# A transformer layer on one core: the signs of w_up transposed by DMA instead of by TensorE

## The chip, the cores and the metric

One core of a Trainium2 chip runs the whole kernel. The metric is the device time of one launch in microseconds (us), the median of several runs. TensorE (PE) multiplies matrices, VectorE (DVE), ScalarE (ACT) and GpSimd (POOL) work on elements, and SyncE (SP) issues the DMAs, both plain ones and transposing ones.

## What is computed

x is 8 x 1024 tokens of 512 channels, float32. The output is x plus two branches, both of the normalised x:

```python
xn = layernorm(x)                       # over 512 channels
# attention over the 16 heads of ONE token, head dimension 32
qkv = xn @ W_qkv + b_qkv;  q = q * SCALE;  k = softmax(k, axis=-1)
attn = einsum('bnhd,bngd->bnhg', q, k);  a = einsum('bnhg,bngd->bnhd', attn, v)
# feed-forward with ternary weights, d_ff = 2048
def ternary_linear(x, w):               # w: (out, in)
    alpha = mean(abs(w))
    w_t = sign(w) * (abs(w) > 0.5 * alpha)      # the value of w_q
    x_norm = x / (rms(x) + 1e-8)
    return einsum('bsd,fd->bsf', x_norm, w_t)
f = ternary_linear(gelu(ternary_linear(xn, w_up)), w_down)
out = x + a + f
```

## The kernel before

The 8192 tokens go through in 16 groups of 512 (four tiles of 128). A group has three parts: 12 projections (four tiles by k, q, v), 16 steps `up(s, f)` with w_up, each for 128 of the 2048 hidden units (L358 to L370), and the down phase, 128 matmuls of 512 columns with w_down (L394 to L412). Between them stand the small per-token attention matmuls, `scores` and `weigh` (L372 to L392). Each engine runs its own list in the order written; semaphores tie the lists together. Groups 1 to 15 are all alike. Group 0 is written by hand (`first_group` on each engine, L447 on TensorE, L816 on VectorE, L1006 on ScalarE, L1122 on POOL), because the weights are prepared inside it.

Preparing w_up: ScalarE sums |w_up| and |w_down| (L903 to L911; the written-out absolute values go to wuT, which serves as a scratch until then), TensorE adds the sums over the partitions (L322), and VectorE makes the thresholds (L559). w_up lies in `region` in four chunks of four row blocks. `masks_up(c)` (L569) makes two masks of chunk c, w > thr and w < -thr. `turn_weights` (L300, called from L467 to L496) turns one quarter of a chunk per n: for each of four 128 x 128 blocks a matmul with the identity and one with its negative, summed in PSUM, so that a bank holds the turned signs. `weights_out` (L921) on ScalarE copies each bank to wuT, the left operand of `up`. There are 16 such banks, in two PSUM buffers in turn.

Preparing w_down: `signs_down(c)` (L575) on VectorE makes w < -thr, and then (w > thr) - that, where w_up's masks had been; so it waits for TensorE's turns of chunk c. SP then transposes by DMA, four DMAs for each chunk, into wdT (`turn_down`, L260), which waits for all 16 turns first, because one of w_up's masks lay in wdT. `down` waits for wdT chunk by chunk in the first group (L398).

VectorE's list in the first group (L840 to L893): for each tile k, mask, sum, q, then `out_turn`, `masks_up`, v, `add_x`; then `mask(0, 3)`, `signs_down(0)`, and the parts and squares of the hidden units (`h_parts`, `h_squares`), with the other three `signs_down` among them; then the sum of squares, the gains, `final`, and the normalised x of group 1. `gelu` on ScalarE waits for the hidden parts of earlier steps (L963), and `square` and POOL's `h_add` are paced by each other in the same way. SP's list (L239 to L289): the loads, the load of the next x (L276), `turn_down`, then the stores and the transposes of group 1's x.

Of the kernel before, what the change touches and what calls it, by code (L numbers as in the profile page):

```python
# [30 lines left out]
P = 128  # L31
# [27 lines left out]
def layer_kernel(nc, x, w_qkv, b_qkv, w_up, w_down, out):  # L59
# [18 lines left out]
    with ExitStack() as ctx:  # L78
# [6 lines left out]
        def sem(name):  # L85
# [42 lines left out]
            "wqkv": ((CC, 3 * C), F32), "wup": ((FC, C), F32), "wdn": ((CC, FF), F32), "up_pos": ((FC, C), F16)})  # L128
        up_pos_at = CC * 3 * C + 2 * FC * C
        pre.update(carve(region[:, up_pos_at:], {"dn": ((4, CC, C), F16)}))  # L130
        pre["up_neg"] = wdT
# [32 lines left out]
        w_bank_names = [("tp0", "tp1")[n % 2] for n in range(16)]  # L164
# [29 lines left out]
        wt_turned = sem("wt_turned")  # L194
        wt_out = sem("wt_out")
# [35 lines left out]
        def _(sp):  # L231
# [27 lines left out]

            def turn_down():  # L260
                sp.wait_ge(wt_turned, 16)
# [6 lines left out]
            def group(s, more):  # L268
                if more:
                    if isinstance(s, int) and s == 0:  # L270
                        sp.wait_ge(proj_done, 12)
# [27 lines left out]
        def _(pe):  # L299
            def turn_weights(first, last_one):  # L300

                for n in range(first, last_one + 1):
                    chunk, quarter, bank = n // 4, n % 4, w_bank_names[n]
                    if quarter == 0:
                        pe.wait_ge(masks_ready, 2 * chunk + 2)
                    if bank in w_bank_names[:n]:
                        pe.wait_ge(wt_out, n - w_bank_names[:n][::-1].index(bank))
# [139 lines left out]
            def first_group():  # L447
# [19 lines left out]
                turn_weights(0, 1)  # L467
# [3 lines left out]
                turn_weights(2, 3)  # L471
# [4 lines left out]
                turn_weights(4, 5)  # L476
                scores(0, 2)
                project_first(3, 1, 0)
                turn_weights(6, 7)
                weigh(0, 2)  # L480
                project_first(3, 2, 2)
                turn_weights(8, 9)
# [3 lines left out]
                turned = {1: (10, 11), 2: (12, 13), 3: (14, 15)}  # L486
                for f in range(FC):
                    if f % 4 == 0:
                        pe.wait_ge(wt_out, f + 4)
# [5 lines left out]
                    if f in turned:  # L495
                        turn_weights(*turned[f])  # L496
# [405 lines left out]
        def _(act):  # L902
# [18 lines left out]
            def weights_out(first, last_one):  # L921

                for n in range(first, last_one + 1):
                    chunk, quarter = n // 4, n % 4
                    if n == 0:
                        act.wait_ge(dn_sum_done, 4)
# [242 lines left out]
```

## Time and profile before

| | us |
|---|---|
| time, median of 3 runs | 1598.17 (1596.56 to 1599.16) |
| the profiled execution: its time | 1598.8 |
| the profiled execution: its span | 1597.1 |
| TensorE busy | 1581.5 (99%) |
| VectorE busy | 1094.3 (69%) |
| ScalarE busy | 708.0 (44%) |
| GpSimd busy | 329.9 (21%) |
| group 0, until group 1's first projection | 137.92 |

The span runs from the first to the last instruction; the time of a run also holds what lies around them. In the rows below, times are counted from the start of the span. A row of a timeline gives start, duration, engine, line, operation, output and input, and in brackets how long the engine was idle before and for whom. An instruction on VectorE or ScalarE can start a little before the one ahead of it is over. Durations of matmuls are modelled, and a busy TensorE is not a TensorE at its peak. The views used here are the page, the chain of waits, the timelines of the engines, the summary of one source line, and the table of short stretches with the granted clock.

### The profile page before, as it was taken

The numbers are of one execution on the slowest core, as the hardware profiler recorded it, in microseconds if no ns is written. First come the engines' busy times: TensorE is split into PE (matmuls) and PEld (weight loads), VectorE is DVE, ScalarE is ACT, GpSimd is POOL, SyncE is SP. The second block draws the span as 40 slices with busy tenths as digits, with TensorE's granted clock in tenths as the row PEclk, the third lists the DMA queues.
The fourth block names the chain that finished last, engine by engine and source line by source line (L and its number), as shares of the span: only waits on it lengthen the run. The fifth ranks groups of instructions, "written<-read, shape, count | busy, mean of one in ns | idle before, by whom it ended". The sixth has DMA issues, their size and how long they took to land.

```text
span 1597.1 us, 50997 instructions
## 1 busy us (share of the span) xinstructions
PE 1581.5 (99%) x22928; PEld 785.2 (49%) x22928; DVE 1094.3 (69%) x1797; ACT 708.0 (44%) x865; POOL 329.9 (21%) x286
## 2 busy tenths in 40 slices
PE   8999999999999999999999999999999999999999
PEld 4544544545455454544545445454554545445454
DVE  8897757857577575766757578575775757667573
ACT  5355516345253452625435163452534526254351
POOL 2031221212212122131212212122121221312120
PEclk9999999999999999999999999999999999999999
DMA  8122020021200102011020200202002020110200
GB/s 335 31 53 54 29 54 29 2 54 29 54 28 23 58 5 54 29 45 38 2 54 29 54 28 3 53 29 54 29 22 52 12 53 29 39 44 2 54 2 28
DMA packets 94410, 66.98 MB, mean 42 GB/s; under 512 B 73584, under 2 KB 73584, under 8 KB 93680
## 3 DMA queue, kind: packets, MB, share of 16 engines
q1 hardware_dynamic: 94192, 63.72, 14.4%
q8 instruction: 180, 2.95, 0.8%
q14 instruction: 38, 0.31, 0.1%
HBM read 29.10 MB, written 16.78 MB: 29 GB/s over the span
## 4 chain that ended last, share of the span: by engine, by line
PE 93%; DVE 3%; DMA 1%; issue 1%; ACT 1%; POOL 0%; SPq 0%; DVEq 0%; ACTq 0%; POOLq 0%
PE proj L352 29%; PE ud L368 27%; PE ud L409 26%; PE sc L380 5%; PE ov L391 5%; PE proj L338 1%; DMA region<-in_L_ffn_w_down_dram 1%; DMA region<-in_L_attn_W_qkv_dram 1%; ACT wq L919 0%; DVE region L579 0%; DVE region L713 0%; POOL wq L1104 0%; DMA xT<-xs 0%; DVE region L581 0%; DVE wq L651 0%
## 5 line engine op out<-in xcount | busy, mean ns | idle before, releaser
L352 PE MATMUL proj<-wq,xT 128*128 128x512 f16 x2160 | 495.6, 379 | 1.3 <-DVE wq L556 1.3
L368 PE MATMUL ud<-xT,wuT 128*128 128x512 f16 x2048 | 475.0, 380 | 2.8 <-ACT wq L965 2.8
L409 PE MATMUL ud<-wdT,region 128*128 128x512 f16 x2048 | 452.2, 379 | 1.0 <-DMA wdT<-region 1.0
L352 PEld LDWEIGHTS proj<-wq,xT 128*128 128x128 f16 x2160 | 211.3, 98 | 256.4 <-DVE wq L556 1.8
L409 PEld LDWEIGHTS ud<-wdT,region 128*128 128x128 f16 x2048 | 197.9, 98 | 233.4 <-DMA wdT<-region 1.5
L368 PEld LDWEIGHTS ud<-xT,wuT 128*128 128x128 f16 x2048 | 193.0, 98 | 227.9 <-issue 6.0
L1104 POOL TENSOR_TENSOR region<-region 128x512 f32<-128x512 f32 x105 | 133.5, 1271 | 780.6 <-DVE region L720 780.6
L965 ACT ACTIVATE region<-ud 128x512 f32<-128x512 f32 x240 | 143.4, 597 | 320.2 <-PE ud L368 319.6
L713 DVE SCALAR_TENSOR_TENSOR region<-region 128x1024 f16<-128x1024 f32 x120 | 147.0, 1225 | 167.4 <-ACT region L980 167.4
L651 DVE SCALAR_TENSOR_TENSOR region<-proj,ln,bias 128x512 f32<-128x512 f32 x180 | 134.5, 747 | 85.4 <-PE proj L352 85.4
L765 DVE SCALAR_TENSOR_TENSOR region<-ud,hn,region 128x512 f32<-128x512 f32 x64 | 47.9, 748 | 160.9 <-PE ud L409 160.3
L937 ACT CAST xs<-xf 128x512 f16<-128x512 f32 x60 | 35.6, 616 | 255.4 <-DVE xf L645 159.5
L985 ACT ACTIVATE region<-region 128x512 f32<-128x512 f32 x60 | 37.8, 630 | 214.8 <-DVE region L662 214.8
L980 ACT ACTIVATE region<-region 128x1024 f16<-128x1024 f32 x120 | 126.8, 1057 | 4.7
L973 ACT ACTIVATE region<-region 128x1024 f32<-128x1024 f32 x120 | 125.0, 1042 | 0.0
L1094 POOL TENSOR_TENSOR region<-region,kinv 128x512 f32<-128x512 f32 x60 | 62.9, 1049 | 191.4 <-DVE kinv L670 191.4
L1089 POOL TENSOR_TENSOR xs<-xf,xs 128x512 f16<-128x512 f32 x60 | 68.7, 1157 | 110.8 <-ACT xs L937 109.8
L380 PEld LDWEIGHTS sc<-region 32*32 32x32 f32 x7680 | 70.5, 104 | 25.4 <-issue 25.4
L391 PEld LDWEIGHTS ov<-region 32*32 32x32 f32 x7680 | 70.5, 104 | 25.4 <-issue 25.4
L720 DVE TENSOR_TENSOR region<-region 128x512 f32<-128x512 f32 x120 | 79.9, 666 | 0.0
L965 ACT ACT_TABLE_LOAD x61 | 78.3, 1283 | 2.2 <-PE ud L368 1.1
L985 ACT ACT_TABLE_LOAD x60 | 77.0, 1283 | 1.1
(127 smaller groups left out, 1197.6 us busy)
## 6 DMA issues: line engine op xcount, KB each, us to landing
out_dram<-region SPq DMA_DIRECT2D x64, 256.0 KB, 2.2
x_next<-in_L_attn_x_dram SPq DMA_DIRECT2D x15, 1024.0 KB, 5.4
region<-in_L_ffn_w_up_dram SPq DMA_DIRECT2D x4, 1024.0 KB, 13.6
region<-in_L_ffn_w_down_dram SPq DMA_DIRECT2D x4, 1024.0 KB, 7.9
region<-in_L_attn_W_qkv_dram SPq DMA_DIRECT2D x3, 1024.0 KB, 9.6
x_next<-in_L_attn_x_dram SPq DMA_DIRECT2D x4, 256.0 KB, 5.6
xT<-xs SPq DMA_TRANSPOSE x60, 3.3
bias<-in_L_attn_b_qkv_dram SPq DMA_DIRECT2D x1, 768.0 KB, 7.1
```

The source lines that it names most:

```text
L352: last = pe.matmul(proj[n % 2][:], xT[:, part, c, i * P:(i + 1) * P], wq16[:, wpart, c, col * C:(col + 1) * C], start=(k == 0), stop=(k == ...
L368: last = pe.matmul(ud[f % 2][:], wuT[:, c, f * P:(f + 1) * P], xT[:, part, c, :], start=(c == 0 and part == 0), stop=(c == CC - 1 and part ...
L380: last = pe.matmul(sc[own, n], at(s, "KT")[own, i % 2, n], at(s, "QT")[own, i % 2, n], start=True, stop=True)
L391: last = pe.matmul(ov[own, n], at(s, "af")[own, i % 2, n], at(s, "VT")[own, i % 2, n], start=True, stop=True)
L409: last = pe.matmul(ud[i % 2][:], hT[:, part, f, i * P:(i + 1) * P], wdT[:, f, :], start=(f == 0 and part == 0), stop=(f == FC - 1 and part ...
L651: dve.scalar_tensor_tensor(out=dst, in0=proj[n % 2][:], scalar=gain[:, i:i + 1], in1=bias[:, col], op0=ALU.mult, op1=ALU.add).then_inc(pro ...
L713: dve.scalar_tensor_tensor(out=dst[1], in0=hp, scalar=H_SCALE, in1=dst[0], op0=ALU.mult, op1=ALU.subtract).then_inc(hlo_ready, 1)
L965: act.activation(at(s, "hf")[:, p % 2, (f % 2) * GT:(f % 2 + 1) * GT], ud[f % 2][:], ACT.Gelu, scale=1.0 / X_SCALE).then_inc(gelu_done, 1)
L973: act.activation(at(s, "hsq").rearrange("p a b -> p (a b)"), at(s, "hf")[:, p % 2], ACT.Square).then_inc(hsq_ready, 1)
L980: act.activation(hT[:, 0, 2 * p:2 * p + 2].rearrange("p a b -> p (a b)"), at(s, "hf")[:, p % 2], ACT.Copy, scale=H_SCALE).then_inc(hhi_rea ...
L985: act.activation(at(s, "kr"), at(s, "kr"), ACT.Exp).then_inc(ke_ready, 1)
L1104: pool.tensor_tensor(at(s, "hacc"), at(s, "hpart")[:, 0] if p == 1 else at(s, "hacc"), at(s, "hpart")[:, p % 2], ALU.add).then_inc(hacc_re ...
```

## The change

The signs of w_up are made and turned in the way of w_down's. `signs_up(c)` makes one tensor of signs per chunk with two VectorE instructions. SP issues 16 DMA transposes, one for each block of 128 hidden units, straight into wuT, ahead of the load of the next x and of `turn_down`. `turn_weights` and `weights_out` go. The masks no longer use wdT, so `turn_down` doesn't wait for the turns. `up` waits for the four transposes of its chunk, and so does `signs_down(c)`, whose output lies where the signs of w_up's chunk c lay.

```diff
+            def turn_up():
+                sp.wait_ge(dn_sum_done, 4)
+                for f in range(FC):
+                    if f % 4 == 0:
+                        sp.wait_ge(masks_ready, f // 4 + 1)
+                    sp.dma_start_transpose(wuT[:, :, f * P:(f + 1) * P], pre["up"][:, f]).then_inc(wuT_in[f // 4], 16)
+
             def turn_down():
-                sp.wait_ge(wt_turned, 16)
...
                     if isinstance(s, int) and s == 0:
+                        turn_up()
                         sp.wait_ge(proj_done, 12)
                         sp.wait_ge(xlo_ready, 4)
...
-            def turn_weights(first, last_one):
...
-                    for m in range(4):
-                        for k in range(2):
-                            src = pre[("up_pos", "up_neg")[k]][:, 4 * chunk + m, quarter * P:(quarter + 1) * P]
-                            last = pe.matmul(flat[bank][:, m * P:(m + 1) * P], src,
-                                             (ident, minus_ident)[k][:], start=(k == 0), stop=(k == 1))
-                    last.then_inc(wt_turned, 1)
...
                 for f in range(FC):
                     if f % 4 == 0:
-                        pe.wait_ge(wt_out, f + 4)
+                        pe.wait_ge(wuT_in[f // 4], 64)
                     up(0, f)
...
-                    if f in turned:
-                        turn_weights(*turned[f])
...
-                w, pos, neg = (pre[name][:, 4 * c:4 * c + 4] for name in ("wup", "up_pos", "up_neg"))
-                dve.tensor_scalar(pos, w, thr[:, 0:1], None, ALU.is_gt).then_inc(masks_ready, 1)
-                dve.tensor_scalar(neg, w, nthr[:, 0:1], None, ALU.is_lt).then_inc(masks_ready, 1)
+            def signs_up(c):
+
+                w, signs = pre["wup"][:, 4 * c:4 * c + 4], pre["up"][:, 4 * c:4 * c + 4]
+                dve.tensor_scalar(signs, w, nthr[:, 0:1], None, ALU.is_lt).then_inc(up_step, 1)
+                dve.wait_ge(up_step, c + 1)
+                dve.scalar_tensor_tensor(out=signs, in0=w, scalar=thr[:, 0:1], in1=signs,
+                                         op0=ALU.is_gt, op1=ALU.subtract).then_inc(masks_ready, 1)
...
-                dve.wait_ge(wt_turned, 4 * c + 4)
+                dve.wait_ge(wuT_in[c], 64)
...
-            def weights_out(first, last_one):
...
-                    act.copy(wuT[:, quarter, chunk * 4 * P:(chunk + 1) * 4 * P], bank).then_inc(wt_out, 1)
```

The calls of `turn_weights` and `weights_out` in `first_group` go with them; `masks_up` becomes `signs_up` in the same places.

## Rows read from the trace of the kernel before

**Rows 1.** The page: busy time; chain by engine; DMA issues.

```profile
PE 1581.5 (99%) x22928; PEld 785.2 (49%) x22928; DVE 1094.3 (69%) x1797; ACT 708.0 (44%) x865; POOL 329.9 (21%) x286
...
PE 93%; DVE 3%; DMA 1%; issue 1%; ACT 1%; POOL 0%; SPq 0%; DVEq 0%; ACTq 0%; POOLq 0%
...
x_next<-in_L_attn_x_dram SPq DMA_DIRECT2D x15, 1024.0 KB, 5.4
```

**Rows 2.** Timeline of TensorE: start, us, engine, line, operation, [idle before].

```profile
63.07 3.70 PE L338 MATMUL proj<-region,x_next 128*128 128x512 f32 x8
67.96 0.23 PE L311 MATMUL tp<-ident,region 128*128 128x128 f16 x1 [1.19 <-DVE wdT L573]
...
89.69 7.07 PE L368 MATMUL ud<-xT,wuT 128*128 128x512 f16 x32 [0.62 <-ACT wq L965]
98.95 8.75 PE L368 MATMUL ud<-xT,wuT 128*128 128x512 f16 x32 [2.19 <-ACT wq L965]
...
113.88 2.76 PE L409 MATMUL ud<-wdT,region 128*128 128x512 f16 x12 [0.98 <-DMA wdT<-region]
...
137.92 2.76 PE L352 MATMUL proj<-wq,xT 128*128 128x512 f16 x12 [1.29 <-DVE wq L556]
```

**Rows 3.** The chain of waits, 30 to 140 us: start, us, what.

```profile
67.96 1.07 PE tp L311 x16
```

**Rows 4.** Timeline of VectorE, 46 to 79 us.

```profile
46.54 0.69 DVE L668 TENSOR_REDUCE ksum<-wq 128x16 f32<-128x512 f32 x1 [3.46 <-ACT wq L985]
...
50.70 1.25 DVE L572 TENSOR_SCALAR region<-region,cst 128x2048 f16<-128x2048 f32 x1
51.85 1.28 DVE L573 TENSOR_SCALAR wdT<-region,cst 128x2048 f16<-128x2048 f32 x1
53.05 0.75 DVE L651 SCALAR_TENSOR_TENSOR wq<-proj,ln,bias 128x512 f32<-128x512 f32 x1
...
71.74 1.28 DVE L573 TENSOR_SCALAR wdT<-region,cst 128x2048 f16<-128x2048 f32 x1
74.62 0.69 DVE L705 TENSOR_TENSOR wq<-sc,same_token 128x512 f32<-128x512 f32 x1 [1.60 <-PE sc L380]
75.23 1.28 DVE L579 TENSOR_SCALAR region<-region,cst 128x2048 f16<-128x2048 f32 x1
...
78.81 1.22 DVE L713 SCALAR_TENSOR_TENSOR region<-wq,region 128x1024 f16<-128x1024 f32 x1
```

**Rows 5.** ScalarE's copies, line 929: ns min/median/max, first and last start.

```profile
L929 ACT CAST wuT<-tp x16: 565/586/599, 44.9 to 84.3; 128x512 f16<-128x512 f32 x16
```

**Rows 6.** Timeline of ScalarE, 44 to 46 us.

```profile
44.90 1.07 ACT L929 CAST wuT<-tp 128x512 f16<-128x512 f32 x2
45.86 0.64 ACT L985 ACTIVATE wq<-wq 128x512 f32<-128x512 f32 x1
```

**Rows 7.** Line 572, first pass of masks_up.

```profile
L572 DVE TENSOR_SCALAR region<-region,cst x4: 1244/1249/1278, 34.2 to 70.6; 128x2048 f16<-128x2048 f32 x4
```

**Rows 8.** Line 581, second pass of signs_down.

```profile
L581 DVE SCALAR_TENSOR_TENSOR region<-region,cst x4: 2352/2796/3241, 76.5 to 104.3; 128x2048 f16<-128x2048 f32 x4
```

**Rows 9.** Timeline of POOL, 103 us, beside the last of these passes.

```profile
103.22 2.18 POOL L1104 TENSOR_TENSOR wq<-wq 128x512 f32<-128x512 f32 x1 [1.83 <-DVE wq L720]
```

**Rows 10.** Line 265, w_down's transposes: ns of issue, and landing.

```profile
L265 SPq DMA_TRANSPOSE wdT<-region x16: 1190/1267/2478, 82.2 to 111.4; - x16
...
DMA to landing us min/median/max: 2.3/2.4/4.3
```

**Rows 11.** Timeline of SP's queue, 60 to 115 us.

```profile
66.80 0.38 SPq L276 DMA_DIRECT2D x_next<-in_L_attn_x_dram  x1
82.17 30.52 SPq L265 DMA_TRANSPOSE wdT<-region  x16
```

**Rows 12.** Line 590, VectorE's first reads of the next x.

```profile
L590 DVE BATCH_NORM_STATS2 stats<-x_next x4: 670/678/683, 112.3 to 115.8; 128x6 f32<-128x512 f32 x4
```

**Rows 13.** Stretches: us, busy by engine (x), PEclk, DMA share, GB/s.

```profile
100.00:102.00 2.00, 2.00 (x6) 0.73 (x5) 1.59 (x1) 1.34 (x3) 1.26 (x1) 0.50 0.29 66
```

More of the change, by code:

```diff
@@ L193, in layer_kernel @@
         wdT_in = [sem(f"wdT_in{c}") for c in range(CC)]
-        wt_turned = sem("wt_turned")
-        wt_out = sem("wt_out")
+        wuT_in = [sem(f"wuT_in{c}") for c in range(4)]
+        up_step = sem("up_step")
         x_loaded = sem("x_loaded")
@@ L299, in _ @@
         def _(pe):
-            def turn_weights(first, last_one):
[L302 to L307, printed above, removed]
-                    for m in range(4):
-                        for k in range(2):
-                            src = pre[("up_pos", "up_neg")[k]][:, 4 * chunk + m, quarter * P:(quarter + 1) * P]
-                            last = pe.matmul(flat[bank][:, m * P:(m + 1) * P], src,
-                                             (ident, minus_ident)[k][:], start=(k == 0), stop=(k == 1))
-                    last.then_inc(wt_turned, 1)
             def turn_x(i):
@@ L466, in first_group @@
                 project_first(2, 0, 1)
-                turn_weights(0, 1)
                 scores(0, 1)
@@ L470, in first_group @@
                 weight_sums(1)
-                turn_weights(2, 3)
                 weigh(0, 1)
@@ L567, in threshold @@
                 dve.wait_ge(pre_thr, 3 * n + 3)
-            def masks_up(c):
-                w, pos, neg = (pre[name][:, 4 * c:4 * c + 4] for name in ("wup", "up_pos", "up_neg"))
-                dve.tensor_scalar(pos, w, thr[:, 0:1], None, ALU.is_gt).then_inc(masks_ready, 1)
-                dve.tensor_scalar(neg, w, nthr[:, 0:1], None, ALU.is_lt).then_inc(masks_ready, 1)
+            def signs_up(c):
[4 more added lines that the diff above has]
+                                         op0=ALU.is_gt, op1=ALU.subtract).then_inc(masks_ready, 1)
             def signs_down(c):
                 w, signs = pre["wdn"][:, :, c * C:(c + 1) * C], pre["dn"][:, c]
-                dve.wait_ge(wt_turned, 4 * c + 4)
+                dve.wait_ge(wuT_in[c], 64)
                 dve.tensor_scalar(signs, w, nthr[:, 1:2], None, ALU.is_lt).then_inc(dn_step, 1)
@@ L851, in first_group @@
                     out_turn(0, n - 1)
-                    masks_up(n - 1)
+                    signs_up(n - 1)
                     v_first(0, n)
@@ L857, in first_group @@
                         weight_max(2, 2)
-                masks_up(3)
+                signs_up(3)
                 mask(0, 3)
@@ L919, in weight_hi @@
                 act.activation(wq16[:, 0, :, own], pre["wqkv"][:, :, own], ACT.Copy, scale=w_gain).then_inc(wq_hi_ready, 1)
-            def weights_out(first, last_one):
[L923 to L926, printed above, removed]
-                    act.wait_ge(wt_turned, n + 1)
-                    bank = flat[w_bank_names[n]]
-                    act.copy(wuT[:, quarter, chunk * 4 * P:(chunk + 1) * 4 * P], bank).then_inc(wt_out, 1)
             def x_hi(g, i):
@@ L1034, in first_group @@
                         square(0, f // 2)
-                    if f in turned and f > 1:
-                        weights_out(*turned[f])
                 weight_hi(0, 1)
```

14 lines of the change are left out of this document (1 added, 13 removed).

## The prediction, made before the change was run

> **What bounds the kernel now.** I read the page first. TensorE is busy for 99% of the span and carries 93% of the chain that ended last [rows 1]. Nearly all of that is the 15 later token groups, whose instructions this change leaves as they are; from 137.92 us on, TensorE works on group 1 without a gap [rows 2]. The edit lies wholly in the first group, so the question is only when group 1 can start. The view for that is the chain of waits of the first group, in order of time [rows 3]. The reader is to see that it is not a chain of matmuls: from 46.5 to 67.9 us it is nearly all VectorE, then comes one set of 16 weight turns (1.07 us), two `up` steps and `scores(0, 3)` on TensorE, and at 74.62 us it is back on VectorE with `mask(0, 3)`. The third view is VectorE's timeline around those points [rows 4]: its two idle times of size are 3.46 us before `k_sum(0, 2)` (for ScalarE) and 1.60 us before `mask(0, 3)` (for TensorE); in the 26 us between them the profile lists no wait of VectorE.
>
> **What goes away on TensorE and ScalarE.** 16 banks of weight turns go, each of 8 matmuls with the identity or its negative; two banks (16 matmuls) take 1.07 us on the chain [rows 3], so TensorE gives up 8 x 1.07 = 8.6 us. ScalarE gives up 16 copies of 0.586 us [rows 5]. Only two pieces of that lie where VectorE has to wait.
>
> (a) ScalarE: `k_exp(0, 2)` starts at 45.86 us, behind the copies that start at 44.90 us, straight after the last sum of |w_down| [rows 6]. Without them it starts at 44.90 us. Its input is ready: VectorE is idle from 43.1 us, and would be from 44.3 us with term (c) for chunk 0. So `k_sum(0, 2)` and all that VectorE does after it come 45.86 - 44.90 = 0.96 us earlier. It can't be more, since that sum ends when its transfer allows.
>
> (b) TensorE: `mask(0, 3)` waits for `scores(0, 3)`, behind `turn_weights(8, 9)`, which waited 1.19 us for `masks_up(2)` [rows 2]. VectorE could have gone on at 71.74 + 1.20 = 72.94 us (1.20 us from the start of such a pass to the next start, 53.05 - 51.85), so it gets back up to 74.62 - 72.94 = 1.68 us [rows 4]. After the change TensorE comes sooner: its last projection ended at 63.07 + 3.70 = 66.8 us even with the turns before it [rows 2]; two `up` steps (16 matmuls, half of 7.07 us for 32) and 1.3 us of scores end by 71.6 us. The wait is gone and VectorE's own work is the bound.
>
> **What comes on VectorE.** (c) Two fast comparisons per chunk become one comparison and one scalar_tensor_tensor on it. The old pair takes 53.05 - 50.70 = 2.35 us from its start to the next instruction's; the new pair is of the same form as `signs_down`, which takes 78.81 - 75.23 = 3.58 us [rows 4]. That is +1.23 us a chunk. Chunk 0, at 34.2 us [rows 7], falls ahead of the 3.46 us of idle time, which hides it; without that cover it costs 1.23 us. Chunks 1 to 3, the first at 50.70 and the last at 70.6 us, lie on the chain: 3 x 1.23 = 3.69 us. Of the four passes of `signs_down`'s second kind some took 3.24 us, not 2.35, with a POOL addition beside them [rows 8, 9]. POOL has next to nothing to do beside chunks 1 to 3, so I take 3.58 us; the upper end for the three together is one such stretch, +0.9 us, the lower end 1.07 us each (2.35 - 1.28, the bare durations), 3.2 us in all.
>
> **What comes on SP's queue and the DMA engines.** (d) 16 transposes of the size of those for w_down: 1.27 us of issue each and 2.4 us to landing, at worst 2.48 (by the profile's figure, which may hold an overlap) and 4.3 us [rows 10]. This trace has none in this place, so I follow each chunk. Chunk 0 goes from 44.9 us on, when the sums that use wuT as a scratch are done: landed by 44.9 + 4 x 1.3 + 2.4 = 52.5 us, wanted at 66. Chunk 1: signs at 54.3, landed by 62, wanted at 79. Chunk 2: signs at 69, landed by 77, wanted at 89.7. Chunk 3: signs at 75.6, landed by 83.4, wanted by `up(0, 12)` at 98.95 us [rows 2]. With 2.48 us an issue and 4.3 us to landing the last is there at 90 us, still early. Cost: nothing, down to 9 us of further delay.
>
> (e) What they are put in front of on SP: the load of x_next for group 1 moves from 66.80 to about 81 us [rows 11]; its first reader starts at 112.3 us [rows 12], and such a load lands in 5.4 us [rows 1]. Behind it stand w_down's transposes, which began at 82.17 us; chunk 0's signs are ready at about 80 and SP is free at about 81.2 us, so they begin within a microsecond of where they did [rows 11]. The last four follow `signs_down(3)`, as before. If they slip, TensorE's wait of 0.98 us at 113.88 us grows first, and there are 1.29 us of slack before 137.92 us [rows 2]. Cost: nothing within that.
>
> (f) New waits: `signs_down(c)` waits for the transposes of chunk c in place of TensorE's turns, 14 us or more after each has landed by (d). Behind it on VectorE would stand `h_parts`, so ScalarE's gelus. Cost: nothing.
>
> **The sum.** VectorE reaches `mask(0, 3)` at 74.62 - 1.68 (b) - 0.96 (a) + 3.69 (c) = 75.67 us, 1.05 us later. What follows on the chain up to 98 us is VectorE, one POOL addition and one square of ScalarE, back to back; the copies taken out there lie beside it. `up(0, 12)` to `up(0, 15)`, next on the chain, take 8.75 us where the 32 matmuls before them take 7.07 [rows 2]; the reason is the clock (below), and I leave it so. The end of the first group hangs on the last `h_parts`, the sum of squares and the gains: VectorE again. So group 1 starts 1.05 us later and all else is as before: span 1597.1 + 1.05 = 1598.2 us, that execution's time 1598.8 + 1.05 = 1599.9. It is 0.6 us above the median of the three runs, 1598.17; against the median the forecast is **1599.2 us**. A measurement of this kernel can tell about 0.2% (3.2 us) from no change; this is within.
>
> **The rivals.** *TensorE sets the first group*, and its 8.6 us come out: 1589.6 us. For it speaks TensorE's 99%; against it, VectorE's 26 us without a listed wait while the turns run, and that TensorE waits 1.19 us for VectorE ahead of a turn. Chance 0.05.
>
> *The clock.* In one place the granted clock fell to 0.50 of full (1.2 in place of 2.4 GHz), 100 to 102 us, behind 2.19 us of idle time [rows 2, 13]. Its price there is 8.75 - 7.07 = 1.7 us. The change takes 8.6 us of work out of TensorE and puts idle time in: by my order of events 2.5 us before `weigh(0, 2)`, 2.5 before `up(0, 2)`, 1.7 before `up(0, 6)`, 2.4 before `up(0, 8)`, and 2 before the down matmuls that need w_down's last chunk. A fall there mostly lands where VectorE gives 2 to 5 us of cover. It decides when two more fall on pieces without cover (the last gelus' `up` steps and the down matmuls, which have 1.29 us): 1599.2 + 2 x 1.7 = 1602.6 us, slower. Once only: 1600.9. For it: these idle times are as long as the one that precedes the fall. Against: TensorE idles 1.19 and 1.29 us elsewhere with no fall behind it, and the trace has only one. Chance 0.10. The Trainium skill's page "TensorE: Matmul & The Clock Gate" (Part 1: The HAM clock gate) says that the array runs at half clock unless its recent activity keeps it up, which speaks against emptying TensorE here. The trace agrees at 100 to 102 us. By the page the sum is this rival's, by VectorE's rows alone the forecast's.
>
> *The transposes don't come in time.* If w_down's last four, behind `signs_down(3)` (its second pass started at 104.3 us [rows 8]), took 2.48 us each and 4.3 to landing, they would land at 108.6 + 9.9 + 4.3 = 122.8 us, 8.9 us later than 113.9; less 1.3 of slack, and not on top of the 1.05: 1598.2 + 7.6 = 1605.8 us. Chance 0.03.
>
> **How the numbers follow.** Forecast 0.82, TensorE 0.05, clock 0.10, transposes 0.03. The forecast's own bounds: (c) at 3.2 us takes off 0.5, and a clock that doesn't fall at 100 us takes off up to 1.0 (VectorE is close behind there, so not all of 1.7): 1597.7 us. The other way a stretched pass, 0.9, and one fall more, 1.7, give 1601.8. The three runs spread from 1596.56 to 1599.16, which adds 1.5 us below and 0.8 above: 1596.2 to 1602.6. Faster by over 0.2% 0.05, within 0.2% 0.83, slower 0.12.
>
> **What would show it.** Right: `k_exp(0, 2)` directly behind the last sum of |w_down|; no idle time on VectorE before `mask(0, 3)`, which starts at about 75.7 us; each `signs_up` 3.6 us; w_down's transposes from 81 to 83 us on; group 1's first projection at 139.0 us. Wrong: VectorE waiting between 46 and 76 us for something that I have not seen; a granted clock of 0.50 in more places; TensorE waiting for wuT; any difference after the start of group 1.

## The result, and the profile after

The changed kernel takes 1600.59 us in the median of 20 runs (1599.51 to 1603.01), the kernel before 1598.01 us in the 20 runs beside it. The ratio is 1.0018, with a 95% interval from 1.0011 to 1.0024: slower by 2.6 us, clear of noise, and still inside the 0.2% that the prediction called no change (the interval reaches a little beyond it). It had put 1599.2 us, 1.4 us too low.

The page after, in the lines that answer to [rows 1]; TensorE has lost 5.5 us of busy time (1581.5 to 1576.0), and the span is 1.8 us longer:

```profile
span 1598.9 us, 50737 instructions
PE 1576.0 (99%) x22800; PEld 778.6 (49%) x22800; DVE 1098.7 (69%) x1797; ACT 699.8 (44%) x849; POOL 331.1 (21%) x286
PE 93%; DVE 3%; issue 2%; DMA 1%; ACT 1%; POOL 0%; SPq 0%; DVEq 0%; ACTq 0%; POOLq 0%
```

TensorE's timeline after (start, duration, engine, line, operation, idle time before and its releaser), which answers to [rows 2]:

```profile
44.75 0.39 PE L317 MATMUL ud<-parts,ones 128*128 128x4 f32 x2 [0.96 <-ACT wuT L895]
45.07 1.34 PE L382 MATMUL ov<-wq 32*32 32x32 f32 x121
48.64 0.26 PE L382 MATMUL ov<-wq 32*32 32x32 f32 x7 [2.23 <-issue]
48.83 8.83 PE L329 MATMUL proj<-region,x_next 128*128 128x512 f32 x16
...
91.67 7.07 PE L359 MATMUL ud<-xT,wuT 128*128 128x512 f16 x32 [2.38 <-ACT wq L940]
100.94 7.07 PE L359 MATMUL ud<-xT,wuT 128*128 128x512 f16 x32 [2.20 <-ACT wq L940]
107.86 5.34 PE L400 MATMUL ud<-wdT,region 128*128 128x512 f16 x24
115.88 2.76 PE L400 MATMUL ud<-wdT,region 128*128 128x512 f16 x12 [2.67 <-DMA wdT<-region]
...
139.68 2.76 PE L343 MATMUL proj<-wq,xT 128*128 128x512 f16 x12 [1.04 <-DVE wq L539]
```

Group 1 starts at 139.68 us, 1.76 us later than before. From there to the end are 1598.9 - 139.7 = 1459.2 us, and 1597.1 - 137.9 = 1459.2 us before: in this pair of profiles the whole difference lies in the first group. The new thing is in the third line. Inside `weigh(0, 1)` TensorE stops for 2.23 us behind 121 of the 128 matmuls that the trace lists (64 calls in float32, two records each). The releaser is "issue". That alone proves little, but kernel.py has no wait inside this loop (L379 to L382), so TensorE doesn't stop for another engine here. Two projections behind it take 8.83 us, not 7.13: the granted clock fell there, not at 100 us, where the last four `up` steps now take 7.07 us ([rows 2] has 8.75). The table of short stretches (columns as in [rows 13]):

```profile
48.00:50.00 2.00, 1.36 (x9) 0.73 (x9) 1.16 (x3) 0.00 (x0) 0.00 (x0) 0.85 0.45 103
50.00:52.00 2.00, 2.00 (x4) 0.81 (x3) 1.96 (x3) 0.00 (x0) 0.00 (x0) 0.50 0.59 101
52.00:54.00 2.00, 2.00 (x5) 0.83 (x4) 1.97 (x1) 0.00 (x0) 0.00 (x0) 0.80 0.02 2
```

VectorE's timeline after, which answers to [rows 4]:

```profile
45.25 0.69 DVE L653 TENSOR_REDUCE ksum<-wq 128x16 f32<-128x512 f32 x1 [1.22 <-ACT wq L960]
...
48.95 0.72 DVE L711 STREAM_TRANSPOSE region<-ov 128x512 f32<-128x512 f32 x1 [0.81 <-PE ov L382]
...
50.34 1.25 DVE L555 TENSOR_SCALAR region<-region,cst 128x2048 f16<-128x2048 f32 x1
51.62 2.35 DVE L557 SCALAR_TENSOR_TENSOR region<-region,cst 128x2048 f16<-128x2048 f32 x1
54.33 0.75 DVE L636 SCALAR_TENSOR_TENSOR wq<-proj,ln,bias 128x512 f32<-128x512 f32 x1 [0.36 <-PE proj L329]
...
73.03 1.28 DVE L555 TENSOR_SCALAR region<-region,cst 128x2048 f16<-128x2048 f32 x1
74.34 2.35 DVE L557 SCALAR_TENSOR_TENSOR region<-region,cst 128x2048 f16<-128x2048 f32 x1
76.61 0.68 DVE L690 TENSOR_TENSOR wq<-sc,same_token 128x512 f32<-128x512 f32 x1
```

The last `signs_up` takes 76.61 - 73.03 = 3.58 us, as term (c) had it, and the wait for TensorE ahead of `mask(0, 3)` is gone, as (b) had it. But there are two waits for TensorE that before had not, 0.81 us in `out_turn(0, 1)` and 0.36 us in `v_first(0, 2)`: the tail of TensorE's stop. `mask(0, 3)` starts at 76.61 us, where 75.67 was forecast. The kernel before has stops of the same kind, in `scores(0, 1)` and `scores(0, 3)`; [rows 2] doesn't show them:

```profile
42.04 0.31 PE L380 MATMUL sc<-wq 32*32 32x32 f32 x11 [1.34 <-issue]
...
74.27 0.31 PE L380 MATMUL sc<-wq 32*32 32x32 f32 x12 [0.67 <-issue]
```

The second was part of the 1.60 us that VectorE waited ahead of `mask(0, 3)`.

ScalarE's last sum of |w_down| and `k_exp(0, 2)` straight behind it, which answers to [rows 6]; and the two groups of transposes on SP's queue (ns of issue min/median/max, first and last start; us from issue to landing):

```profile
44.51 0.19 ACT L895 ACTIVATION_READ_ACCUMULATOR wuT<-region 128x1 f32 x1
44.61 0.61 ACT L960 ACTIVATE wq<-wq 128x512 f32<-128x512 f32 x1
```

```profile
L264 SPq DMA_TRANSPOSE wuT<-region x16: 1191/1267/2398, 44.7 to 81.7; - x16
...
DMA to landing us min/median/max: 2.3/3.4/4.4
...
L270 SPq DMA_TRANSPOSE wdT<-region x16: 1189/1267/2069, 83.6 to 113.4; - x16
...
DMA to landing us min/median/max: 2.3/2.6/5.9
```

No matmul waits for wuT. w_down's transposes begin at 83.6 us, 0.6 us later than the prediction allowed, and TensorE waits 2.67 us for the last of them.

### The profile page after: what moved, and what is told of

Read it like the earlier page. It is cut to its first block, busy times and chain, and to the rows that moved or that the text cites. A ratio compares the mean times of both kernels' runs of the same rounds, so it can differ in the third digit from the quotient of the medians.

```text
span 1598.9 us, 50737 instructions
## 1 busy us (share of the span) xinstructions
PE 1576.0 (99%) x22800; PEld 778.6 (49%) x22800; DVE 1098.7 (69%) x1797; ACT 699.8 (44%) x849; POOL 331.1 (21%) x286
## 3 DMA queue, kind: packets, MB, share of 16 engines
q8 instruction: 179, 2.93, 0.8%
## 4 chain that ended last, share of the span: by engine, by line
PE 93%; DVE 3%; issue 2%; DMA 1%; ACT 1%; POOL 0%; SPq 0%; DVEq 0%; ACTq 0%; POOLq 0%
PE proj L343 29%; PE ud L359 27%; PE ud L400 26%; PE ov L382 5%; PE sc L371 5%; PE proj L329 1%; DMA region<-in_L_ffn_w_down_dram 1%; DMA region<-in_L_attn_W_qkv_dram 1%; ACT wq L904 0%; DVE wq L705 0%; DVE region L564 0%; DVE region L698 0%; POOL wq L1071 0%; DMA xT<-xs 0%; DVE wq L636 0%
## 5 line engine op out<-in xcount | busy, mean ns | idle before, releaser
L382 PEld LDWEIGHTS ov<-region 32*32 32x32 f32 x7680 | 70.5, 104 | 25.4 <-issue 25.4
```

Source lines behind the costliest of these rows:

```text
L382: last = pe.matmul(ov[own, n], at(s, "af")[own, i % 2, n], at(s, "VT")[own, i % 2, n], start=True, stop=True)
```

## The experiments

Each kernel ran in five rounds, with the kernel before beside it. The median of the kernel before was 1597.79 to 1598.45 us in the different sets of rounds, so a difference of half a microsecond between two rows of the table tells nothing; the ratio is to the kernel before of the same rounds. Since all is equal behind the start of group 1, that start is the reading of a profile. It moves with one thing that no edit touches: the last w_down load lets ScalarE's sum end at 41.5 us in one execution and at 44.9 in another. Only three profiles have it at 44 us or later, the pair of the comparison and e9; in the others it ended by 43.3. So the table has `mask(0, 3)` from that end too; where the sum ends early, other waits take its place and the difference comes out longer.

| kernel | sum ends | mask(0, 3) | from sum | group 1 | from mask | median us | ratio (95%) |
|---|---|---|---|---|---|---|---|
| before | 44.87 | 74.62 | 29.75 | 137.92 | 63.30 | 1598.01 | |
| changed | 44.70 | 76.61 | 31.91 | 139.68 | 63.07 | 1600.59 | 1.0018 (1.0011 to 1.0024) |
| e1 transposes later | 43.29 | 75.40 | 32.11 | 138.71 | 63.31 | 1600.82 | 1.0010 (1.0002 to 1.0019) |
| e2 fillers everywhere | 41.60 | 74.97 | 33.37 | 139.36 | 64.39 | 1600.04 | 1.0008 (1.0000 to 1.0017) |
| e3 fast second pass | 42.41 | 72.36 | 29.95 | 136.66 | 64.30 | 1597.72 | 0.9999 (0.9990 to 1.0007) |
| e4 VectorE's part alone | 41.94 | 76.89 | 34.95 | 142.14 | 65.25 | 1603.09 | 1.0029 (1.0017 to 1.0040) |
| e5 w_down sums later | 43.29 | 75.54 | 32.25 | 140.02 | 64.48 | 1600.90 | 1.0016 (1.0007 to 1.0025) |
| e6 fillers late | 42.63 | 77.09 | 34.46 | 140.15 | 63.06 | 1600.52 | 1.0017 (1.0008 to 1.0025) |
| e7 e5 and e6 | 42.28 | 75.83 | 33.55 | 138.88 | 63.05 | 1599.82 | 1.0014 (1.0005 to 1.0023) |
| e8 signs on ScalarE, POOL | 42.17 | 70.83 | 28.66 | 135.72 | 64.89 | 1596.38 | 0.9983 (0.9973 to 0.9992) |
| e9 changed, signs_down(3) sooner | 44.04 | 75.94 | 31.90 | 138.96 | 63.02 | 1599.59 | 1.0009 (1.0000 to 1.0018) |
| e10 e8, additions cut | 41.54 | 67.31 | 25.77 | 133.12 | 65.81 | 1595.77 | 0.9986 (0.9977 to 0.9995) |
| e11 e10 and signs_down(3) sooner | 41.57 | 67.59 | 26.02 | 132.10 | 64.51 | 1593.52 | 0.9972 (0.9962 to 0.9982) |
| e12 before, signs_down(3) sooner | 41.76 | 72.98 | 31.22 | 136.04 | 63.06 | 1597.22 | 0.9996 (0.9987 to 1.0006) |

### Does TensorE stop because of the transposes? (e1)

```diff
 def turn_up():
     sp.wait_ge(dn_sum_done, 4)
+    sp.wait_ge(proj_done, 9)
```

> The changed kernel, with one wait more on SP: the first transpose of w_up goes only after projection 9 of the first group (about 53 us in place of 44.7). In the changed kernel's profile TensorE stopped for 2.23 us inside weigh(0, 1), 46.4 to 48.6 us, with nothing released to it, then ran at clock 0.50 from 50 to 52 us, and VectorE waited 0.81 and 0.36 us for it. Theory A (the first four transposes, in flight in that stretch, hold up TensorE's supply of instructions): the stop shrinks to 1.3 us or less, no fall of the clock at 50 us, VectorE's two waits go, mask(0, 3) starts at 75.4 us in place of 76.6 and group 1 at 138.5 in place of 139.7 us; the time is 1.2 us below that of the changed kernel. Theory B (the stop comes from where the burst of small matmuls now stands, whatever the DMAs do): the stop stays at about 2.2 us, mask(0, 3) at 76.6, group 1 at 139.7 us, the same time.

Measured: 1600.82 us, and TensorE's timeline has the same stop in the same place, 121 matmuls in, before a single transpose of w_up had been issued:

```profile
44.03 1.21 PE L383 MATMUL ov<-wq 32*32 32x32 f32 x121 [0.30 <-issue]
47.42 0.26 PE L383 MATMUL ov<-wq 32*32 32x32 f32 x7 [2.18 <-issue]
```

VectorE's two waits are there too (0.83 and 0.36 us). `mask(0, 3)` did start at 75.4 us, the very number of theory A, but for another reason: the w_down load was 1.4 us sooner. From the end of the sum it is 32.11 us against 31.91. Theory A fell, B held.

### The matmuls given back as fillers (e2)

```diff
+def fill(banks):
+    for _ in range(8 * banks):
+        pe.matmul(flat["tp1"][:, 0:P], ident[:], ident[:], start=True, stop=True)
 ...
 project_first(2, 0, 1)
+fill(2)
 scores(0, 1)
 ...
 weight_sums(1)
+fill(2)
 weigh(0, 1)
```

and so on in the old places.

> The changed kernel, with 16 matmuls of 128 columns that nobody reads at each of the eight places where the weight turns had been (8.6 us of TensorE's time, no waits on other engines). Theory A (VectorE bounds the first group; TensorE only matters where it is late at weigh(0, 1)): the fillers ahead of weigh(0, 1) make it 0.9 us later, so VectorE waits some 1.7 us there in place of 0.81; group 1 starts at 140.0 to 140.7 us. Theory C (the half clock that follows TensorE's idle time is what the change costs beyond VectorE's own work): no fall of the clock, so group 1 starts at 138.6 us and the time is 1 us below the changed kernel's. Theory B of the other run (the place of the burst): the stop of 2.23 us shrinks or moves to scores(0, 1), as in the kernel before, where it was 1.34 us.

Measured: 1600.04 us, group 1 at 139.36 us. The stop went back to where it had been in the kernel before, into `scores(0, 1)`, behind 117 matmuls, and none is left in `weigh(0, 1)`:

```profile
39.15 1.19 PE L375 MATMUL sc<-wq 32*32 32x32 f32 x117
41.22 0.31 PE L375 MATMUL sc<-wq 32*32 32x32 f32 x11 [0.88 <-issue]
46.12 1.41 PE L386 MATMUL ov<-wq 32*32 32x32 f32 x128
```

So the place of the stop belongs to the list of instructions on TensorE, and taking the 128 turning matmuls out (22928 to 22800 on the page, and as many weight loads; 32 of them stood ahead of `weigh(0, 1)`) had moved it. In the kernel before it fell (1.34 us) while VectorE had idle time ahead of `k_sum(0, 2)`; in the changed kernel it falls where VectorE soon needs the result. On the clock the run is not decisive: the start of group 1 is between what the two theories gave, with one fall of the clock in the down matmuls in this profile.

What a stop ends with can be read from the traces, though no edit tests it. The page lists a DMA queue of the kind "instruction": 179 packets and 2.93 MB in the changed kernel, so 16 KB each. The 14 profiles of this document have 18 stops of 0.2 us or more inside a run of `scores` or `weigh`, all in the first group. Every one of them ends 1.1 to 1.6 us after a packet of this queue is over. The DMA view of the half microsecond in which the packet starts, 46.0 to 46.5 us in the changed kernel and 42.0 to 42.5 us in e10 below (packets, MB, share of 16 engines; 0.166 x 16 x 0.5 us = 1.3 us):

```profile
q8 instruction: 1, 0.02, 16.6%
...
q8 instruction: 1, 0.02, 12.0%
```

In the changed kernel the packet runs from 46.01 to 47.34 us; TensorE stops at 46.41 and goes on at 48.64. In the kernel before it runs from 39.78 to 40.72 us, and the stop is from 40.69 to 42.04; in e10 from 42.25 to 43.21, and the stop is from 44.19 to 44.59. From the start of the packet to the end of the stop are 2.2 to 2.9 us each time. So a stop is long where the packet starts late: 0.1 to 0.5 us ahead of the stops of over 2 us, 0.9 to 2.6 us ahead of those under 1.4. I read this as TensorE having run out of its own instructions until the next piece of the list came. The times speak for it in 18 of 18 stops; that it is the cause is not shown by an experiment.

### VectorE's passes (e3, e4)

```diff
-dve.scalar_tensor_tensor(out=signs, in0=w, scalar=thr[:, 0:1], in1=signs, op0=ALU.is_gt, op1=ALU.subtract)
+dve.tensor_scalar(signs, w, thr[:, 0:1], None, ALU.is_gt)
```

> The changed kernel, with signs_up's second instruction a tensor_scalar compare (w > thr) as in the kernel before in place of the scalar_tensor_tensor; the mask for w < -thr is overwritten and so left out of the computation. Theory A (the 1.23 us a chunk on VectorE are the cost): three times 1.23 come off the chain, mask(0, 3) at 72.9 us in place of 76.6, with TensorE's scores(0, 3) now close behind at about 72.4; group 1 at 136.0 to 136.6 us in place of 139.7; time 3.1 to 3.7 us below the changed kernel's, 0.5 to 1.5 below the kernel before. Rival (transposes and clock cost more than VectorE): under 2 us below the changed kernel's.

This kernel leaves the mask w < -thr out of the result. Measured: 1597.72 us, 2.9 us below the changed kernel and level with the kernel before; `mask(0, 3)` at 72.36 us (72.9 expected), group 1 at 136.66 us. VectorE's timeline has the old price again:

```profile
64.63 1.24 DVE L555 TENSOR_SCALAR region<-region,cst 128x2048 f16<-128x2048 f32 x1
65.91 1.28 DVE L557 TENSOR_SCALAR region<-region,cst 128x2048 f16<-128x2048 f32 x1
```

This is the largest part of the change's cost, as forecast. It came out 0.2 us short of the range expected. TensorE's stop now made VectorE wait longer (1.17 and 1.10 us), which gives back some of the 3.7, and behind the mask 64.30 us passed in place of 63.07. The chain of waits of this run goes through w_down's transposes: TensorE waits for them for as long as in the changed kernel's profile, but the twelve matmuls behind the wait run at half clock:

```profile
111.61 4.26 PE L400 MATMUL ud<-wdT,region 128*128 128x512 f16 x12 [2.67 <-DMA wdT<-region]
```

```diff
 # the kernel before, with signs_up as changed
-for k in range(2):
-    src = pre[("up_pos", "up_neg")[k]][:, 4 * chunk + m, quarter * P:(quarter + 1) * P]
-    last = pe.matmul(flat[bank][:, m * P:(m + 1) * P], src, (ident, minus_ident)[k][:], start=(k == 0), stop=(k == 1))
+src = pre["up"][:, 4 * chunk + m, quarter * P:(quarter + 1) * P]
+last = pe.matmul(flat[bank][:, m * P:(m + 1) * P], src, ident[:], start=True, stop=True)
```

> The kernel before, with VectorE's part of the change alone: signs_up as changed, one tensor of signs; TensorE turns it with one matmul with the identity for each block, 4 for a bank in place of 8, and ScalarE copies the banks as before; no transpose of w_up by DMA. Theory A: VectorE pays 3 x 1.23 us, gets back 1.68 us at mask(0, 3) only in part, nothing at k_exp(0, 2): mask(0, 3) at 76.6 us (74.6 before), group 1 at 139.9 us, time 2.0 us above the kernel before, about the changed kernel's. Rival (the DMA transposes are what costs): group 1 at 138.5 us or earlier, clearly below the changed kernel.

Measured: 1603.09 us, 5.1 us above the kernel before and 2.5 above the changed one. `mask(0, 3)` seems to be where it was expected (76.89 against 76.6), but that is luck, as in e1: ScalarE's sum ended 2.9 us sooner than in the profile of before. Beside e12 below, whose list up to the mask is that of the kernel before and whose sum ended as early, the mask is 76.89 - 72.98 = 3.9 us later, not 2.0. Group 1 is 2.2 us later than expected (142.14 us). So the loss comes without any DMA transpose of w_up. That those transposes cost nothing at all doesn't follow from this run, since it has costs of its own: TensorE has to wait for the signs, and for w_down's transposes:

```profile
70.72 0.62 PE L310 MATMUL tp<-ident,region 128*128 128x128 f16 x8 [3.38 <-DVE region L572]
...
116.85 4.45 PE L407 MATMUL ud<-wdT,region 128*128 128x512 f16 x12 [3.37 <-DMA wdT<-region]
```

The miss behind `mask(0, 3)` is the second line: 3.37 us of waiting for w_down's last transposes, then twelve matmuls in 4.45 us, not 2.76, at half clock. The chain of waits of this run goes through these transposes; in the two profiles of the comparison it goes past them.

### The wait for the sums, the clock, and w_down's last transposes (e5, e6, e7, e9, e12)

```diff
-weight_sums(1)
 weigh(0, 1)
 project_first(2, 2, 2)
+weight_sums(1)
```

> The changed kernel, with TensorE's addition of the |w_down| sums (which waits for ScalarE's last sum, 0.96 us in the changed kernel's profile) moved from ahead of weigh(0, 1) to behind projection 9; its reader, threshold(1), runs 10 us later. Theory A (VectorE's waits of 0.81 and 0.36 us at 49 and 54 us are TensorE being late, by the wait for the sums and the stop of 2.23 us): weigh(0, 1) can start near 44 us, both waits go or fall below 0.3 us, and mask(0, 3) starts 30.8 us after the end of the last |w_down| sum in place of 32.0; the time is 1.2 us below the changed kernel's. Rival (TensorE stops for longer instead, since what it stops for comes at its own time): the two waits stay, no gain.

Measured: 1600.90 us, no gain. `mask(0, 3)` is 32.25 us behind the end of the sum. TensorE comes to `weigh(0, 1)` sooner and stops for as long:

```profile
43.91 1.40 PE L382 MATMUL ov<-wq 32*32 32x32 f32 x124 [0.69 <-issue]
47.61 0.32 PE L382 MATMUL ov<-wq 32*32 32x32 f32 x4 [2.29 <-issue]
```

VectorE waits 1.2 us for it. So it is the stop that delays, not the wait of 0.96 us for the sums. From the `up` steps on, this kernel has the changed kernel's list. Its profile shows what the changed kernel's doesn't, half clock behind the same wait of 2.67 us for w_down's last transposes:

```profile
114.79 4.45 PE L400 MATMUL ud<-wdT,region 128*128 128x512 f16 x12 [2.67 <-DMA wdT<-region]
```

Group 1 then starts 64.48 us behind the mask in place of 63.07, and the chain goes through the transposes, as in e2 and e3.

```diff
 if f == 2:
     weigh(0, 3)
+if f in (5, 7, 11):
+    fill(3)
 ...
     # in down(s, i, g), ahead of its wait for w_down's last chunk
+    if s == 0 and g == 6:
+        fill(4)
```

> The changed kernel, with matmuls of 128 columns that nobody reads only in TensorE's idle stretches of the later part of the first group: 24 after up(0, 5), up(0, 7) and up(0, 11), 32 ahead of the wait for w_down's last chunk. Clock theory (half-clock stretches that follow idle time, in this part and above all in the down matmuls behind the wait for w_down's last chunk, cost 1 us in the median run; the changed kernel's runs have a mean granted clock of 0.9974, the kernel before 0.9990): mean granted clock over the runs back to about 0.998 or more, median 0.7 to 1.5 us below the changed kernel's. VectorE theory alone: same median within 0.3 us.

Measured: 1600.52 us, the changed kernel's within 0.1 us, with a mean granted clock of 0.9979 (0.9974 in the changed kernel's runs). The gain of 0.7 to 1.5 us is not there. In the profile the fillers do what they should: the wait for w_down's last chunk is 0.89 us and the matmuls behind it run at full clock. The profile also has a stop of 2.60 us in `weigh(0, 1)`, with VectorE waiting 1.4 and 1.5 us; the fillers stand behind it, so this is how one execution differs from another. The run doesn't speak for the clock theory.

> The changed kernel with both edits: the |w_down| sums later and the fillers in the later part. If the 2.6 us of the change are VectorE's passes net of what it gets back (1.05), TensorE being late at 49 and 54 us (1.2) and the clock (the rest, under 1), then this leaves about 1.0 us: 1599.0 us beside 1598.0 for the kernel before. If the loss is VectorE's passes alone, nothing changes: 1600.6.

Measured with both edits: 1599.82 us, half way between 1599.0 and 1600.6, with an interval that holds either. Inconclusive.

```diff
 # changed kernel (e9) and kernel before (e12)
-if p in (2, 5):
-    signs_down({2: 2, 5: 3}[p])
+if p in (2, 4):
+    signs_down({2: 2, 4: 3}[p])
```

> The changed kernel with signs_down(3) one pair of hidden parts earlier on VectorE (behind h_squares(0, 4) in place of (0, 5)). VectorE's total work is the same; w_down's last transposes can go some 2 to 3 us sooner. If TensorE's wait for them (2.67 us in the changed kernel's profile) and the half clock that can follow it in the down matmuls cost about 1 us in the median run: wait under 0.5 us, 0.5 to 1.2 us below the changed kernel. If they lie beside VectorE's chain: no difference. Against it: ScalarE's square and gelu wait for the parts that now come later, which could cost 1 to 2 us.

> The kernel before with signs_down(3) one pair of hidden parts earlier, as in the run on the changed kernel that came out at 1599.6 us in place of 1600.6. If what that edit gave there was a cost of the change (TensorE empties earlier, so waits longer for w_down's last transposes and then runs at half clock), it gives nothing here, where that wait was 0.98 us: 1597.7 to 1598.3 us. If it is a gain of its own, of the same order in both kernels: 1597.1 us or less.

Measured: 1599.59 us on the changed kernel (1.0 us less), 1597.22 us on the kernel before (0.8 less than 1598.01, 1.2 less than the 1598.45 beside it). The second lies between its two expectations, nearer to the one of a gain of its own. As far as the runs can tell, the edit gives as much in both kernels, so what it gives is not a cost of the change. But each single gain is at the edge of what the intervals tell from nothing (e12's ratio is 0.9987 to 1.0006, and e9's interval overlaps that of the changed kernel), and in e9's profile group 1 starts 63.02 us behind the mask, as in the changed kernel's.

### A version that beats both (e8, e10, e11)

VectorE bounds this stretch and ScalarE is idle there, so the signs go to ScalarE. Sign(w + thr) and Sign(w - thr) of a chunk are added on POOL to twice the sign, gelu's scale is halved, the transposes stay. All three versions have e5's edit too.

```diff
+def signs_up(c):    # on ScalarE
 ...
+    act.activation(a, w, ACT.Sign, bias=thr[:, 0:1]).then_inc(up_step, 1)
+    act.activation(b, w, ACT.Sign, bias=nthr[:, 0:1]).then_inc(up_step, 1)
 ...
+def signs_sum(c):   # on POOL
 ...
+    pool.wait_ge(up_step, 2 * c + 2)
+    pool.tensor_tensor(a, a, b, ALU.add).then_inc(masks_ready, 1)
 ...
-scale=1.0 / X_SCALE
+scale=0.5 / X_SCALE
```

> A version that takes the signs of w_up off VectorE: ScalarE, idle from 45 to 61 us in the changed kernel, makes Sign(w + thr) and Sign(w - thr) of a chunk (2 x 1.9 us), POOL adds them (twice the sign; gelu's scale is halved), SP transposes as in the change; the |w_down| sums later as in the other run. Theory A (VectorE's work bounds the first group up to mask(0, 3)): four times 3.6 us leave VectorE, TensorE becomes the bound there, and mask(0, 3) starts at 69 to 71 us in place of 76.6; the rest of the chain is as before, group 1 at 132.5 to 134.5 us, time 1593 to 1595 us, 3 to 5 us below the kernel before. Rival: POOL's additions (4.6 us or more each for 2048 columns) end too late, so that the transposes of w_up reach TensorE late and mask(0, 3) doesn't gain: 1598 us or more.

Measured: 1596.38 us, ratio 0.9983 (0.9973 to 0.9992): faster than both. Below the kernel before of the same rounds it is 1.4 us by the medians and 2.7 by the ratio, where 3 to 5 were expected; its 11 spans fall into two groups, 4 of 1589.9 to 1591.8 us and 7 of 1594.1 to 1595.6. `mask(0, 3)` is at 70.83 us, inside the 69 to 71 forecast. Two things are in the way. VectorE's `add_x`, 0.65 us in the changed kernel, takes 3.40 us beside POOL's long additions (the timelines of VectorE and of POOL):

```profile
51.80 3.40 DVE L713 TENSOR_TENSOR region<-region 128x512 f32<-128x512 f32 x1
```

```profile
46.55 8.11 POOL L1044 TENSOR_TENSOR region<-region,wdT 128x2048 f16<-128x2048 f16 x2 [1.73 <-ACT wdT L895]
```

POOL's row holds two additions back to back, the second from 50.59 to 54.65 us. `add_x` starts inside the second and ends 0.55 us behind it. The other slow `add_x` (67.50 us, 3.40 too) stands in the same way to the second addition of the next pair. And group 1 starts 64.89 us behind the mask, not 63.1: TensorE waits 3.07 us for w_down's last transposes, and the next twelve matmuls take 4.35 us at half clock.

```diff
 # signs_sum(c) on POOL
-a, b = (pre[name][:, 4 * c:4 * c + 4].rearrange("p a b -> p (a b)") for name in ("up", "up_b"))
-pool.tensor_tensor(a, a, b, ALU.add).then_inc(masks_ready, 1)
+for f in range(4 * c, 4 * c + 4):
+    a, b = pre["up"][:, f], pre["up_b"][:, f]
+    pool.tensor_tensor(a, a, b, ALU.add).then_inc(masks_ready, 1)
 ...
 # turn_up() on SP
-    if f % 4 == 0:
-        sp.wait_ge(masks_ready, f // 4 + 1)
+    sp.wait_ge(masks_ready, f + 1)
```

> The version with the signs on ScalarE and POOL, with POOL's four additions of 2048 columns cut into sixteen of 512, and each transpose waiting for its own. In the uncut version VectorE's add_x (0.65 us elsewhere) took 3.40 us twice, each time beside two of POOL's 4.05 us additions, and 2.2 us were lost once waiting for TensorE. Theory (VectorE's operations with two inputs from SBUF stand still while one of POOL's additions runs, so shorter ones let it in sooner): add_x at 0.65 to 1.7 us, mask(0, 3) 27 us or less after the last sum of |w_down| in place of 28.7, time 1 to 2.5 us below the uncut version. Rival (a constant price per column of POOL's): the same VectorE time in total, no gain.

Measured: `add_x` takes 1.33 and 0.75 us, each time ending 0.54 to 0.55 us behind the POOL addition during which it started, and `mask(0, 3)` comes 25.77 us behind the sum. The median is 1595.77 us, 0.6 us less than uncut, where 1 to 2.5 were expected; the ratios, 0.9986 and 0.9983, don't tell the two apart. So the cut shows in VectorE's times and not in the kernel's. What VectorE gained, the down phase took back in part:

```profile
107.90 4.45 PE L400 MATMUL ud<-wdT,region 128*128 128x512 f16 x12 [3.60 <-DMA wdT<-region]
```

> Both edits: signs on ScalarE and POOL in sixteen additions, and signs_down(3) one pair earlier. In the uncut version's profile TensorE waited 3.07 us for w_down's last transposes and ran the next matmuls at half clock; if that wait is on the chain there, this is 1 us below the run with the split alone (1593 to 1595 us, 3 to 5 us below the kernel before); if not, the same.

Measured: 1593.52 us, ratio 0.9972 (0.9962 to 0.9982), 4.5 us below the kernel before and 7.1 below the changed one. TensorE's timeline no longer waits for the transposes, and the 36 matmuls run at full clock:

```profile
102.34 7.93 PE L400 MATMUL ud<-wdT,region 128*128 128x512 f16 x36 [1.91 <-issue]
...
132.10 2.77 PE L343 MATMUL proj<-wq,xT 128*128 128x512 f16 x12 [1.84 <-DVE wq L539]
```

Here `signs_down(3)` earlier gave 2.2 us (1595.77 to 1593.52, in the same rounds), against 1 us in the changed kernel. It fits that the wait for w_down's last transposes was 3.60 us in e10 and 2.67 in the changed kernel: the sooner TensorE is through its `up` steps, the more these transposes are the bound.

## Why the prediction was right or wrong

**The bound: right.** The chain of the first group was VectorE's, not TensorE's. The 8.6 us of turns did not come out, and taking 1.23 us off each of VectorE's passes (e3) gave 2.9 us. The range, the 0.2% and the mechanism held; one term was missing, and the nearness of the number owes something to luck (below).

**(a) ScalarE: right in this pair, 0.16 us small.** `k_sum(0, 2)` starts 46.54 - 45.25 = 1.29 us sooner, of which 0.17 is the load. "It can't be more" was a little too strict, since `k_exp(0, 2)` starts before the sum ahead of it is over.

**(b) TensorE at `mask(0, 3)`: right.** The wait of 1.60 us is gone. It was not the turns alone: 0.67 us of it was TensorE's own stop in `scores(0, 3)`.

**(c) VectorE's passes: right.** 3.58 us each. Chunk 0's second pass took longer, and the idle time hid it.

**(d), (e), (f) SP's queue and the new waits: right in this profile.** All w_up transposes landed in time. Those of w_down began 1.4 us later than before, not within a microsecond, and the wait at the down matmuls grew from 0.98 to 2.67 us (2 had been foreseen) without reaching the chain. "Cost: nothing" holds only while the clock stays up behind that wait: with the same 2.67 us and half clock behind it, e2, e3 and e5 have it on the chain, and group 1 starts 64.3 to 64.5 us behind the mask, not 63.1.

**The step that failed** is in the sum: "VectorE reaches `mask(0, 3)` at 74.62 - 1.68 (b) - 0.96 (a) + 3.69 (c) = 75.67 us". It took TensorE to be early everywhere once the turns were gone. TensorE stopped for 2.23 us in `weigh(0, 1)`, a stop that no other engine ended, was 1.1 us too late for VectorE there and, with the clock at half behind it, 0.4 us too late again: 0.81 + 0.36 = 1.17 us that had no term. From the end of the w_down sum to the mask the forecast says 29.75 + 1.05 = 30.80 us, and the profile 31.91. The trace of before held the hint, a stop of the same kind in `scores(0, 1)`, which I had not priced because it cost nothing where it was, and another in `scores(0, 3)`. e1 shows that the transposes don't cause it, e5 that the wait for the sums doesn't, e2 that it moves with the instructions. Its end follows a packet of the instruction queue each time; what decides when that packet starts stays open.

**What the pair of profiles hides: the load.** In both profiles of the comparison the last load of w_down came late, so VectorE had idle time ahead of `k_sum(0, 2)` that covered chunk 0's longer pass, and term (a) came out. In nine of the 14 profiles the sum ended by 42.7 us instead, so that this cover was thin or gone. With such an early load stand e12, whose list up to the mask is that of the kernel before, and e6, whose list up to there is the changed kernel's. VectorE's timelines of e12 (first row) and of e6 (the rest):

```profile
43.42 0.69 DVE L668 TENSOR_REDUCE ksum<-wq 128x16 f32<-128x512 f32 x1 [0.77 <-ACT wq L985]
...
43.96 0.69 DVE L661 TENSOR_REDUCE ksum<-wq 128x16 f32<-128x512 f32 x1
...
48.30 0.72 DVE L719 STREAM_TRANSPOSE region<-ov 128x512 f32<-128x512 f32 x1 [1.44 <-PE ov L386]
...
54.81 0.75 DVE L644 SCALAR_TENSOR_TENSOR wq<-proj,ln,bias 128x512 f32<-128x512 f32 x1 [1.50 <-PE proj L333]
```

`k_sum(0, 2)` is 0.54 us later with the change, not 1.29 sooner, because the cover that the prediction named for chunk 0 is gone, and TensorE's stop costs VectorE 2.9 us. `mask(0, 3)` and group 1 are both 4.1 us later (77.09 against 72.98, 140.15 against 136.04), where the pair with a late load has 2.0 and 1.8. These are single executions on either side; the medians' 2.6 us lie between. The forecast was built on one execution, and on the milder case; that it came within 1.4 us is partly luck.

**The clock rival.** In the profile there is one fall as before, moved from the last `up` steps (where it cost 63.30 - 63.07 = 0.2 us of the chain) to 50 us. Over the runs it fell more often: the mean granted clock is 0.9974 in the 20 runs of the changed kernel and 0.9991 in 87 runs of the kernel before. The profiled execution, at 0.999, is one of only three of the 20 with so high a clock. In the 87 runs the median span is 1595.5 us at a clock of 1.000, 1596.4 at 0.999 and 1598.8 at 0.998 (7 runs), and in the 20 it is 1597.9 us at 0.999 (3 runs) and 1599.3 at 0.996 (6 runs), so longer runs have a lower clock. The rival put the time at 1600.9 us with one fall more, nearer to the 1600.59 measured than the forecast's 1599.2. With the load set equal the pair of profiles accounts for 31.91 - 29.75 - 0.23 = 1.9 of the 2.6 us, 0.23 being what the changed kernel gains behind the mask. The rest may be the clock or the early loads; the runs don't separate the two. e6, made to show the clock's part, didn't, and e7 left it open.

**The range and the chances.** The time is inside the range, the ratio within 0.2%, and 1.4 us of the 3.4 above the forecast were used.

## What to carry to other kernels

When work is taken off an engine that isn't the bound, price what it is turned into on the engine that is: here two fast compares became a compare and a three-operand pass, 1.23 us a chunk, and only the covers on both sides kept the loss to 2.6 us. Check in more than one execution that a cover is there: here a load that came early took one away. Look also for stops of the lightened engine that no other engine ended and that were covered: they move with its instruction list, and the new place may have no cover. And if the bounding engine has an idle neighbour, give it the new work, in pieces short enough not to block, and then look at what is next late.

## What the runs showed of the hardware

- TensorE can stop inside a run of 128 matmuls of 32 x 32 for 0.2 to 2.6 us with no semaphore to wait for. The stop in `weigh(0, 1)` comes behind 121 matmuls in the changed kernel and in e1, e3, e6 and e9, behind 124 with the sums later (e5, e7, e8, e10, e11), with transposes in flight or not. All 18 such stops end 1.1 to 1.6 us after a 16 KB packet of the DMA queue "instruction" is over.
- A VectorE addition with both inputs in SBUF (0.65 us alone) took 3.40 us when it started during a POOL addition of 4.05 us, and 0.75 to 1.45 us during one of a quarter of the size (e10, e11). In all six cases it ended 0.54 to 0.55 us behind that POOL addition, also where the next one followed back to back. The Trainium skill's page "SBUF — State Buffer" (SBUF: two separate sides) says that VectorE's two-input operations and GpSimd's hold a shared pair of ports in turn, each for a whole instruction; the trace agrees.
- Idle time of 2.2 to 2.7 us on TensorE was followed by a granted clock of 0.50 in some places and not in others: not at 100.94 us of the changed kernel behind 2.20 us, but there in the kernel before behind 2.19 us. In the down matmuls a fall behind the same wait of 2.67 us cost 1.2 to 1.4 us of the start of group 1 (63.07 to 64.30, 64.39 and 64.48 us behind the mask in e3, e2 and e5), at the last `up` steps 0.2.
- A transposing DMA of 128 KB within SBUF took 1.27 us of SP's queue in the median (1.19 to 2.40) and 2.3 to 4.4 us to land for w_up, up to 5.9 for w_down.
